# Input normalisation, selection and the bf16 parts of a scan's input staged differently, in a one-core kernel of two layers

**Trace summary.** One profiled execution on the slowest core, in us unless ns is written; L12 is line 12 of the kernel. 1 busy time (PEld: TensorE's weight loads), 2 busy tenths in 40 slices (PEclk: granted clock), 3 DMA queues, 4 the chain that ended last, 5 costly groups with the idle time before them and its releaser, 6 DMA issues. The chain is left out here.

```text
span 4462.3 us, 72667 instructions
## 1 busy us (share of the span) xinstructions
PE 3672.8 (82%) x22760; PEld 2244.3 (50%) x22761; DVE 3389.9 (76%) x5197; ACT 2640.9 (59%) x4951; POOL 1400.4 (31%) x1075
## 2 busy tenths in 40 slices
PE   1598998669786977999999999999999997593279
PEld 1133333348456973555555555555555554283268
DVE  5799999777443435898999999999898997676723
ACT  1666766435224756777777777777777774250045
POOL 1177777655471013110112121111221100153533
PEclk9899999865678986888898989888888888655589
DMA  1000000233212220000000000000000000421222
GB/s 47 0 1 0 0 0 0 90 86 124 66 64 62 67 76 12 6 10 7 10 10 11 6 11 10 9 7 10 11 10 6 10 3 10 167 57 43 87 83 68
DMA packets 172664, 151.60 MB, mean 34 GB/s; under 512 B 21834, under 2 KB 147547, under 8 KB 171876
## 3 DMA queue, kind: packets, MB, share of 16 engines
q1 hardware_dynamic: 158532, 117.77, 8.8%
q0 software_dynamic: 13824, 29.98, 2.2%
HBM read 88.47 MB, written 59.72 MB: 33 GB/s over the span
## 5 line engine op out<-in xcount | busy, mean ns | idle before, releaser
L2237 DVE COPY_PREDICATED at_tab<-at_bit,at_tab 128x1040 f32<-128x1040 int16 (+5 forms) x384 | 837.9, 2182 | 37.5 <-issue 0.5
L478 POOL TENSOR_TENSOR sc_drive<-sc_num,sc_wx 128x1024 f32<-128x1024 f32 x128 | 456.2, 3564 | 180.4 <-DVE sc_wx L497 111.4
L1906 PE MATMUL at_pa<-at_qz,at_kf 32*128 32x512 f32 x512 | 309.1, 955 | 9.7 <-ACT at_th L2058 4.0
L502 DVE TENSOR_TENSOR_SCAN sc_h<-sc_decay,sc_drive 128x1024 f32<-128x1024 f32 x128 | 292.0, 2281 | 5.6 <-POOL sc_drive L478 5.6
L2120 ACT ACTIVATE at_pr<-at_at,at_mx 128x128 f32<-128x128 f32 x1024 | 271.8, 417 | 31.4 <-DVEq L2227 24.5
L1832 POOL DMA_INDIRECT at_yt<-ys,at_from_row x136 | 268.6, 1975 | 60.5 <-issue 60.5
L2073 ACT ACTIVATE at_vint<-at_pa,at_cols 128x512 int32<-128x512 f32 x256 | 176.1, 688 | 178.1 <-PE at_pa L1915 177.6
L1846 POOL TENSOR_TENSOR at_xb<-at_x_in,at_bo 128x512 f32<-128x512 f32 x16 | 50.3, 3144 | 732.5 <-DVEq L2221 732.5
L1915 PEld LDWEIGHTS at_pa<-at_tri,at_th 128*128 128x128 f32 x2048 | 247.1, 194 | 48.2 <-issue 29.7
L1588 ACT ACTIVATE f_hid<-f_pf,f_ws 128x128 f32<-128x128 f32 x840 | 240.6, 369 | 45.9 <-PE f_pf L1541 45.7
L1944 PE MATMUL at_at<-at_over,all_ident 128*128 128x512 f32 x512 | 262.0, 593 | 2.7 <-DVEq L2255 2.6
(11 more groups left out here) (342 smaller groups left out, 8158.3 us busy)
## 6 DMA issues: line engine op xcount, KB each, us to landing
x<-m_x_in SPq DMA_DIRECT2D x48, 256.0 KB, 2.5
m_x_in<-x SPq DMA_DIRECT2D x48, 256.0 KB, 3.7
f_xr<-xs SPq DMA_DIRECT2D x76, 129.0 KB, 2.1
f_xr<-xs SPq DMA_DIRECT2D x140, 64.0 KB, 1.8
ys<-f_yo SPq DMA_DIRECT2D x136, 64.0 KB, 1.6
r_x_in<-x SPq DMA_DIRECT2D x32, 256.0 KB, 2.7
W_wt<-in_l0f_cat SPq DMA_DIRECT2D x1, 4624.0 KB, 16.9
W_wt<-in_l1f_cat SPq DMA_DIRECT2D x1, 4624.0 KB, 15.8
```

Source lines behind the costliest of these rows:

```text
L478: pool.tensor_tensor(drive[:, s], num[:, s], wx[:, s], ALU.mult).then_inc(drive_done, 1)
L502: dve.tensor_tensor_scan(h[:, :], decay[:, n % 2], drive[:, n % 2], 0.0, ALU.mult, ALU.add)
L1906: pe.matmul(pa[:, n % 2].rearrange("p (h q) -> p h q", h=HG), kf[own, c[2], tok_of(c)], qz[own, c[2], :, tok_of(c)], start=True, stop=True ...
L2237: dve.copy_predicated(tab[:, c, :, 0:n], bit[:, k % 2, :, 0:n], tab[:, c, :, 1 << k:W])
```

**Old kernel.**

- time, median of 3: 4461.04 us (4460.84 to 4462.08)
- the profiled execution: 4464.12 us, span 4462.3 us
- busy: PE, DVE, ACT, POOL: 3672.8, 3389.9, 2640.9, 1400.4 us
- `phase_norm_in`: from 3.4 us (first load issued) to 76.2 us (last copy)
- `phase_select`: from 76.9 us (first load issued) to 185.5 us
- `phase_scan`: from 186.6 us

**Reference program.**

```python
    def _L0_attn_ref(x, delta_W, delta_b, B_W, B_b, C_W, C_b, A_log, dt_bias, tau, Wi_W, Wi_b, Wr_W, sel_W, sel_b, h0):
        gc = x.mean(axis=1)
        inp_sig = gc @ Wi_W.T + Wi_b
        cur = jnp.broadcast_to(h0, (Bsz, Ns))
        rec = cur @ Wr_W.T
        tau_c = jnp.clip(tau, 0.1, 10.0)
        dh_dt = (-cur + jnp.tanh(inp_sig + rec)) / tau_c[None, :]
        new_h = cur + DT * dh_dt
        sel = jax.nn.sigmoid(new_h @ sel_W.T + sel_b)
        xs = x * sel[:, None, :]
        delta = jax.nn.softplus(xs @ delta_W.T + delta_b + dt_bias)
        Bm = xs @ B_W.T + B_b
        Cm = xs @ C_W.T + C_b
        A = -jnp.exp(A_log)
        A_d = jnp.exp(A[None, None] * delta[..., None])
        factor = jnp.where(jnp.abs(A)[None, None] < 1e-06, delta[..., None], (A_d - 1.0) / A[None, None])
        B_d = factor * Bm[:, :, None, :]
        ...
        _, ys = jax.lax.scan(step, h_init, (A_d.transpose(1, 0, 2, 3), B_d.transpose(1, 0, 2, 3), xs.transpose(1, 0, 2), Cm.transpose(1, 0, 2)))
        return ys.transpose(1, 0, 2)
    ...
    x = x + _L0_attn_ref(_layernorm(x, axis=-1), L0_attn_delta_W, L0_attn_delta_b, ...)
    x = x + _L0_xattn_ref(_layernorm(x, axis=-1), ctx_1024, ctx_1024, ...)
    x = x + _L0_ffn_ref(_layernorm(x, axis=-1), ...)
    x = x + _L1_attn_ref(_layernorm(x, axis=-1), ...)
    x = x + _L1_xattn_ref(_layernorm(x, axis=-1), ctx_1024, ctx_1024, ...)
    x = x + _L1_ffn_ref(_layernorm(x, axis=-1), ...)
```

**Change tried.**

- `phase_norm_in`: the loops are written out. VectorE takes the statistics of group g, then applies group g-1, then sums group g-3's columns into `means`. There are four input buffers instead of two, and ScalarE's copies have no `hold`. SyncE issues the 14 loads of `phase_select` after the first four groups of x; their tiles are made before this phase (`select_tiles`).
- `phase_select`: no loads and no reduction. GpSimd multiplies `xn_t` by `sel`, one group at a time, and TensorE waits for each group. ScalarE takes delta with Relu instead of Identity and takes the logarithm of a quarter after every fourth group. GpSimd adds the logarithms of the first three quarters to delta, VectorE those of the last.
- The bf16 parts are made on all 96 partitions at once, with a factor of 0 or -1 per partition (`part_of`): five VectorE instructions a group instead of seven.

In the diff, lines that are taken out stand in the listing above and are marked by "...".

```diff
@@ -118,161 +118,169 @@
     return x.rearrange("a s d -> (a s) d").rearrange("(g t p) d -> g p t d", p=P, t=T)
...
+def phase_norm_in(nc, w, x, xn_t, const, guard, sel):
+    NX, AG = 4, GT // S
     with Phase(nc, "ni") as ph:
...
+        x_in = ph.sb("x_in", [P, NX, T, D])
         xn = ph.sb("xn", [P, 2, T, D])
...
+        stats = ph.sb("stats", [P, T, 6])
         mean_var = ph.sb("mean_var", [P, 2, T, 2])
         spread, rstd = ph.sb("spread", [P, 2, T]), ph.sb("rstd", [P, 2, T])
         tr = ph.psum("tr", [P, 2, GT])
...
+        x_loaded = [ph.sem(f"x_loaded{k}") for k in range(NX)]
+        stats_done, rstd_done = ph.sem("stats_done"), ph.sem("rstd_done")
         normed, turned, kept = ph.sem("normed"), ph.sem("turned"), ph.sem("kept")
         src = token_groups(x)
+        cols, dcols = sel["cols"], sel["dcols"]
+        loads = ((sel["wi_t"][:, :], w["wi_t"]), (sel["wr_t"][:, :], w["wr_t"]), (sel["sel_t"][:, :], w["sel_t"]),
+                 (cols[:, 0:1], w["h0"]), (cols[:, 1:2], w["tau"]), (cols[:, 2:3], w["wi_b"]),
+                 (dcols[:, 0:1], w["sel_b"]), (dcols[:, 1:2], w["delta_b"]), (dcols[:, 2:3], w["dt_bias"]),
+                 (sel["delta_wt"][:, :], w["delta_wt"]), (sel["bc_wt"][:, :], w["bc_wt"]),
+                 (sel["bc_bias"][:, :], w["bc_bias"]), (guard["a_log"][:, :], w["a_log"]),
+                 (guard["bc_pick"][:, :], w["bc_pick"]))
         block = ph.block()
         @block.sync
         def _(sp):
...
+            for g in range(G):
+                if g >= NX:
+                    sp.wait_ge(normed, g - NX + 1)
+                sp.dma_start(x_in[:, g % NX], src[g]).then_inc(x_loaded[g % NX], 16)
+                if g == NX - 1:
+                    for to, frm in loads:
+                        sp.dma_start(to, frm).then_inc(sel["loaded"], 16)
+            sp.wait_ge(sel["loaded"], 16 * len(loads))
         @block.vector
         def _(dve):
...
+            for g in range(G + 3):
+                if g < G:
+                    dve.wait_ge(x_loaded[g % NX], 16 * (g // NX + 1))
+                    ln_stats(dve, x_in[:, g % NX], stats, mean_var[:, g % 2], const["eps5"], spread[:, g % 2])
+                    dve.drain().then_inc(stats_done, 1)
+                if 1 <= g < G + 1:
+                    k = g - 1
+                    dve.wait_ge(rstd_done, k + 1)
+                    if k >= 2:
+                        dve.wait_ge(turned, k - 1)
+                    ln_apply(dve, xn[:, k % 2], x_in[:, k % NX], mean_var[:, k % 2], rstd[:, k % 2])
                     dve.drain().then_inc(normed, 1)
...
+                if g >= 3:
+                    k = g - 3
+                    dve.wait_ge(kept, k + 1)
+                    dve.tensor_reduce(sel["means"][:, k * AG:(k + 1) * AG],
+                                      xn_t[:, k * GT:(k + 1) * GT].rearrange("d (a s) -> d a s", s=S), AX.X, ALU.add)
         @block.gpsimd
         def _(pool):
...
+            for g in range(G):
+                pool.wait_ge(stats_done, g + 1)
+                ln_rstd(pool, spread[:, g % 2], const["minus_half"], rstd[:, g % 2]).then_inc(rstd_done, 1)
         @block.tensor
         def _(pe):
...
+            for g in range(G):
+                pe.wait_ge(normed, g + 1)
+                if g >= 2:
+                    pe.wait_ge(kept, g - 1)
+                for t in range(T):
+                    last = pe.transpose(tr[:, g % 2, t * P:(t + 1) * P], xn[:, g % 2, t, :], const["ident"])
+                last.then_inc(turned, 1)
         @block.scalar
         def _(act):
...
+            for g in range(G):
+                act.wait_ge(turned, g + 1)
+                act.activation(xn_t[:, g * GT:(g + 1) * GT], tr[:, g % 2, :], ACT.Copy).then_inc(kept, 1)
+def select_tiles(ph):
+    R = 3 * 2 * N
+    shapes = {"wi_t": [D, N], "wr_t": [N, N], "sel_t": [N, D], "cols": [N, 8], "dcols": [D, 4], "means": [D, A],
+              "delta_wt": [D, D], "bc_wt": [D, R], "bc_bias": [R, 1]}
+    return {k: ph.sb(k, shape) for k, shape in shapes.items()} | {"loaded": ph.sem("loaded")}
+def phase_select(nc, w, xn_t, const, delta, split, guard, tmp, sel_in):
+    with Phase(nc, "sl") as ph:
+        cols, dcols = sel_in["cols"], sel_in["dcols"]
         h0, tau, wi_b, c1, c2, th_bias = (cols[:, k:k + 1] for k in range(6))
...
         th = ph.sb("th", [N, A])
         sel = ph.sb("sel", [D, A])
...
         R = 3 * 2 * N
+        AG, NQ = GT // S, 4
+        part_of = ph.sb("part_of", [R, 2])
         full = ph.sb("full", [R, 2, GT])
         part = ph.sb("part", [R, 2, GT], BF16)
         pz = ph.psum("pz", [P, 2, GT])
         pbc = ph.psum("pbc", [R, 2, GT])
         p_rec, p_sig, p_sel = (ph.psum(n, [P, 512]) for n in ("p_rec", "p_sig", "p_sel"))
...
+        psig, thd, newh, col_ready, psel, seld = (ph.sem(n) for n in ("psig", "thd", "newh", "col_ready", "psel", "seld"))
+        gated, z_ready, z_kept, bc_ready, bc_kept = (ph.sem(n) for n in ("gated", "z_ready", "z_kept", "bc_ready", "bc_kept"))
+        logs, rec_ready = ph.sem("logs"), ph.sem("rec_ready")
+        quarters = [slice(q * TOK // NQ, (q + 1) * TOK // NQ) for q in range(NQ)]
+        groups = [slice(g * GT, (g + 1) * GT) for g in range(G)]
         block = ph.block()
...
         @block.tensor
         def _(pe):
...
+            pe.matmul(p_rec[0:N, 0:1], sel_in["wr_t"][:, :], h0, start=True, stop=True).then_inc(rec_ready, 1)
+            pe.matmul(p_sig[0:N, 0:A], sel_in["wi_t"][:, :], sel_in["means"][:, :], start=True, stop=True).then_inc(psig, 1)
             pe.wait_ge(newh, 1)
...
+            pe.matmul(p_sel[:, 0:A], sel_in["sel_t"][:, :], th[:, :], start=True, stop=True).then_inc(psel, 1)
+            for g in range(G):
+                pe.wait_ge(gated, g + 1)
+                if g >= 2:
+                    pe.wait_ge(z_kept, g - 1)
+                pe.matmul(pz[:, g % 2], sel_in["delta_wt"][:, :], xn_t[:, groups[g]], start=True, stop=True)\
+                  .then_inc(z_ready, 1)
+                if g >= 2:
+                    pe.wait_ge(bc_kept, g - 1)
+                pe.matmul(pbc[:, g % 2], sel_in["bc_wt"][:, :], xn_t[:, groups[g]], start=True, stop=True)\
+                  .then_inc(bc_ready, 1)
         @block.scalar
         def _(act):
...
             act.activation(guard["a"][:, :], guard["a_log"][:, :], ACT.Exp).then_inc(col_ready, 1)
             act.wait_ge(psig, 1)
             act.wait_ge(col_ready, 2)
             act.activation(th[:, :], p_sig[0:N, 0:A], ACT.Tanh, bias=th_bias, scale=1.0 / S).then_inc(thd, 1)
             act.wait_ge(psel, 1)
             act.activation(sel[:, :], p_sel[:, 0:A], ACT.Sigmoid, bias=dcols[:, 0:1]).then_inc(seld, 1)
...
+            for g in range(G):
+                act.wait_ge(z_ready, g + 1)
+                act.activation(tmp[:, groups[g]], pz[:, g % 2], ACT.Abs, bias=dcols[:, 3:4])
+                act.activation(delta[:, groups[g]], pz[:, g % 2], ACT.Relu, bias=dcols[:, 3:4]).then_inc(z_kept, 1)
+                act.drain()
+                act.activation(tmp[:, groups[g]], tmp[:, groups[g]], ACT.Exp, scale=-1.0)
+                if g % (G // NQ) == G // NQ - 1:
                     act.drain()
...
+                    c = quarters[g // (G // NQ)]
+                    act.activation(tmp[:, c], tmp[:, c], ACT.Ln, bias=1.0).then_inc(logs, 1)
+        @block.gpsimd
+        def _(pool):
+            pool.wait_ge(seld, 1)
+            for g in range(G):
+                xs = xn_t[:, groups[g]].rearrange("d (a s) -> d a s", s=S)
+                pool.tensor_tensor(xs, xs, sel[:, g * AG:(g + 1) * AG].rearrange("d (a o) -> d a o", o=1)
+                                   .broadcast_to((D, AG, S)), ALU.mult).then_inc(gated, 1)
+            for q in range(NQ - 1):
+                c = quarters[q]
+                pool.wait_ge(logs, q + 1)
+                pool.tensor_tensor(delta[:, c], delta[:, c], tmp[:, c], ALU.add)
+            pool.drain()
         @block.vector
         def _(dve):
...
+            for k in range(2):
+                for j in range(3):
+                    dve.memset(part_of[j * 32:(j + 1) * 32, k:k + 1], -1.0 if j > k else 0.0)
             dve.tensor_scalar(c1, tau, 0.1, 10.0, ALU.max, ALU.min)
             dve.drain()
             dve.reciprocal(c1, c1)
@@ -300,31 +308,22 @@
             dve.tensor_tensor(guard["inv"][:, :], guard["inv"][:, :], guard["far"][:, :], ALU.mult)
             dve.drain()
             dve.tensor_scalar(guard["minus_inv"][:, :], guard["inv"][:, :], -1.0, None, ALU.mult)
...
+            for g in range(G):
+                j = g % 2
+                dve.wait_ge(bc_ready, g + 1)
+                dve.tensor_scalar(full[:, j], pbc[:, j], sel_in["bc_bias"][:, 0:1], None, ALU.add).then_inc(bc_kept, 1)
+                dve.drain()
+                dve.tensor_copy(part[:, j], full[:, j])
+                dve.drain()
+                dve.scalar_tensor_tensor(full[:, j], part[:, j], part_of[:, 0:1], full[:, j], ALU.mult, ALU.add)
```

(57 more changed lines are left out.)

17 lines of the change are left out of this document (removed).

**After the run.** Faster: a run takes 0.93% less time than it did.

| | before | changed |
|---|---|---|
| time, median of 4 | 4461.56 us (4460.84 to 4462.26) | 4422.23 us (4418.76 to 4424.18) |
| ratio | | 0.9907, 95% interval 0.9894 to 0.9919 |
| profiled execution | span 4462.3 us | 4418.76 us, span 4416.7 us |
| first product of the selection | 109.3 us | 70.1 us |
| VectorE's first pass of the selection loop | 113.1 us | 73.5 us |

The change saved 39.3 us, and 38.0 us of it are there when the scan begins. Three lines of the timeline of the kernel before give the starts of its gate, of its selection loop and of its scan.

What follows compares the result with a forecast made beforehand. The phases of the first 187 us run one after another, so whatever the scan's start gains, the end gains. Savings of 37 + 10 + 7 - 4 = 50 us gave 4411 us, range 4401 to 4423.

Steps and rivals of the forecast that it cites:

- The norm: Normalisation up to the selection: groups of 3.4 to 3.5 us, first selection matmul from 109.3 to about 72.5 us, 37 us saved.
- The five passes that split B and C into bf16 parts: Selection loop on VectorE: five passes should take 3.3 us a group instead of 3.96, saving 10 us over 16 groups.
- the 4 us allowed for the engines of the selection loop waiting for one another: Selection loop: 4 us taken off the gain for ScalarE's logarithms with table loads and TensorE's products sharing VectorE's limit.
- its sentence on how the time could end slower: GpSimd's gate and sums slow VectorE's casts, TensorE's later stages get less clock: over 50 us lost, 4475 us; slower 0.01.
- The closing sums: End of the selection: sums go from four of 2.2 us to one, saving 7 us.

**Why the prediction was right in direction and range, and which step missed.**

The prediction said 4411 us, 4401 to 4423, faster. The time was 4422.2 us, a gain of 39.3 us where 50 were forecast. That it lies in the range is partly luck: it does so by 0.8 us, two of the four executions were above 4423 us, and a term missed by 14 us was partly made up for by another that came out 2.5 us better.

**Main cause.** The scan starts 38.0 us earlier (148.6 us instead of 186.6), and what follows is the same code and takes about as long (4273.6 us against 4275.0, by the medians). The gain is nearly all from the normalisation and from what was moved into it. A kernel with that part alone, and the selection as before but with its loop written out, started its scan at 152.1 us: 34.5 of the 38.0 us, 31.6 of them there when its gate multiply begins and 2.9 from the written-out loop.

**The norm, forecast 37 us up to the first selection product, measured 39.2.** Applying a group one behind its statistics took away the 1.2 us wait for GpSimd's power. VectorE's idle time between groups of the old loop, 5.8 us in all, went as well, which the prediction did not count. A group takes 3.59 us where 3.4 to 3.5 were forecast and 4.3 taken before. Its end came at 64.6 us, not at 76.2. The 14 loads, which had cost 12 us, ended long before they were used, and the whole reduction of 8.69 us is gone. TensorE waits for the gate's first 512 columns alone, where it had waited for all 8,192 (8.69 us). This step was right, and a little too low.

**The five passes that split B and C into bf16 parts, forecast 3.3 us a group, measured 3.32.** Where nothing disturbs it, VectorE takes 3.32 us a group instead of 3.96. Put back to seven passes, the changed kernel started its scan 8.5 us later, so the saving is on the path.

**The step that failed is the 4 us allowed for the engines of the selection loop waiting for one another: it was 17.8 us, and not for the reasons named.** ScalarE's logarithms with their table loads, and TensorE's products at the lower clock, were expected to share the limit. They did not: ScalarE waited 23.2 us for TensorE and TensorE 26.5 us for VectorE, which itself waited only once, 4.8 us at the start. The loss was VectorE held by GpSimd. Beside the gate multiplies of 512 columns, its passes with two SBUF inputs took 1.37 us instead of 0.75 and its casts up to 1.11 instead of 0.42: 5.7 us. During each of GpSimd's sums of 2,048 columns (4.67 to 5.01 us) one pass of 0.42 or 0.75 us took 3.90 to 4.83 us: 11.7 us. The last 0.4 us are one idle gap, which stands in the loop with these sums taken off GpSimd too. So the loop did not get 6 us shorter, as 10 less 4, but 7.3 us longer (70.8 us against 63.5). The prediction named this contention, but only in its sentence on how the time could end slower, and gave it no price in the sum.

That GpSimd's sums made the 11.7 us is shown by moving them: with all four sums on VectorE, 6.6 us of work more, the scan started 5.6 us earlier (143.0 us), and the loop took 16 x 3.32 us plus 5.7, which are the holds beside the gate and that gap; the logarithms and table loads of each quarter had stayed where they were. With GpSimd out of the selection altogether every pass ran in 0.75 or 0.42 us and the scan started at 145.5 us, 3.1 us ahead of the changed kernel and 2.5 us behind the one that gave GpSimd the gate alone: the gate was worth moving, the sums were not. And with the sums cut into pieces of 512 columns no pass was held for more than 0.91 us, the sums cost about 8 us instead of 11.7, and GpSimd needed 6.19 us for what took it 4.67. This fits that each engine waits for the other's instruction to end. The Trainium skill states such a rule in "SBUF — State Buffer", section "Who interferes with whom": VectorE instructions with two SBUF inputs contend with GpSimd instructions that read SBUF, casts in a two-port mode contend with GpSimd too, and the one that issues first has the shared ports for its whole instruction. The traces agree: the pass that reads PSUM with one input kept its 0.74 us beside GpSimd, and the three passes that ran into a sum of 2,048 columns ended 0.3 to 0.6 us after it.

**The closing sums, forecast 7 us, measured 6.6.** One sum of 2.28 us instead of 8.90 us for four. But this gain was paid for with the 11.7 us of holds, so as a trade it lost.

**Up to the scan the account closes:** 39.5 us to VectorE's first pass of the loop, less 7.3 in the loop, plus 6.6 in the closing sums, less 0.8 in the barrier after them (1.90 against 1.14 us), is 38.0.

**What stays open.** The stages behind the scan do not take the same time in every kernel, although their code is the same. In the kernel with the normalisation alone they took 4250 us, in all the others 4265 to 4275, and 20 us of that are in the attention stage, 2114 us against 2132 to 2141, with 573 us at TensorE's lower clock against 607 to 618. That kernel therefore took 4402.2 us, 20 less than the changed one, though its scan starts 3.5 us later. With 3.7 us of scratch passes ahead of the scan, and on another chip, it took 4427.6 us with a stage of 2135 us; so its selection alone does not make the stage short, but delay and chip were not told apart. Nor does it come from leaving GpSimd out: the changed kernel without GpSimd in its selection had 2132.6 us in the stage. Nor did the same moment of beginning, within 1 us, bring it to the changed kernel when that was delayed by 3.8 us, on that other chip too. The chip alone does not make it either: on the chip of the kernel with the norm alone, three variants of the changed kernel had 2132 to 2140 us. What selects the short form was not found. It does not carry the 39 us, 38.0 of which are there before the scan.

**What to carry to other kernels.**

Work handed to GpSimd is not free for VectorE: where VectorE sets the pace, price every GpSimd instruction that reads and writes SBUF as a hold on the next VectorE cast or two-input pass, up to its whole length (here 3.5 to 4.1 us for each sum of 2,048 columns that would have cost VectorE 2.28). Give GpSimd such work where VectorE would otherwise stand waiting for it, as with the gate here, whose first 512 columns let the loop begin (2.5 us gained in spite of 5.3 us of holds); not the work that VectorE can do after its loop for less. In pieces the holds were shorter, but still cost more than the work. And measure a change at the head of a kernel by the moment at which the untouched part begins, since the rest can move by 20 us on its own.

**What the runs showed of the hardware that was not expected.**

- A kernel with 3.7 us of passes added at 152 us took 25.4 us longer, on another chip. The trace puts 20 us of it into a stage of 2,100 us with the same instructions, where TensorE spent 573 us at 1.2 GHz without the added passes and 618 us with them. No run tells the added passes from the chip.
- The kernel before, a single program, took 4451.0 to 4473.6 us in seven executions on one chip, and 4460.8 to 4462.3 us in four executions at another time.
- A loop written out ran its seven VectorE passes in 3.78 us instead of 3.96, 3 us in 16 groups. ScalarE, which in the old norm loop reloaded its table in every second group (8 loads of 1.28 us), loaded it once in the written-out one; no wait of VectorE in the norm is put down to one of these loads.
